# Cross-attention on one core: stacks in two transfers with long rows, first maxima through ScalarE's queue, weights by columns, a later second x

## The chip, the core and the metric

One NeuronCore of a Trainium2 chip runs the whole kernel in one launch. The metric is device time in microseconds, lower is better. Its engines are TensorE (PE), VectorE (DVE), ScalarE (ACT), GpSimd (POOL) and SyncE (SP), which here only issues transfers; 16 DMA engines move the data.

## The reference

16 sequences of 512 queries and 512 context rows, width 512, 16 heads of 32, all float32:

```python
Q = split_heads(query @ Wq.T + bq); K = split_heads(key @ Wk.T + bk); V = split_heads(value @ Wv.T + bv)
scores = einsum('bhqd,bhkd->bhqk', Q, K) / sqrt(32)
scores = where(mask == 0, -1e9, scores)
attn = softmax(scores)
out = einsum('bhqk,bhkd->bhqd', attn, V).reshape(B, 512, 512) @ Wo.T + bo
x = out + query
return (x - mean) / sqrt(var + 1e-5) * ln_g + ln_b
```

## The kernel before

**Units.** A group is four heads of one sequence (64 groups), a unit is one group with one block of 128 keys or queries (256 units). All engines step through the same y, from -15 (the prologue) to 257. In unit y TensorE does the shifted scores of unit y, the plain scores of unit y + 6, the context of unit y - 1 and half each of two projection tiles (Q, K, V or O, of 128 columns or rows). `Plan.SLOT` and `FIRST_SLOT` say which tile stands in which unit.

**Precision by halves.** Every float32 product is made of rounded high parts (hi) and remainders (lo): hi*hi + hi*lo + lo*hi. For the scores that is done in one matmul of 96 rows: `q_stack` holds per head the rows hi, lo, hi (32 each), `k_stack` hi, hi, lo. Rows 96 and 97 hold the negated maxima's parts on the Q side and -1 on the K side, for the shifted scores.

**The way of a Q or K tile.** TensorE's projection; eviction as hi (`evacuate`, L722, ScalarE, some by VectorE) and lo (`finish_tile`, L886, VectorE); SyncE stores both to DRAM (`keep_halves`, L403) and loads them from there into the stack, three transfers of 32 partitions each (`stack`, L416). The next eviction into the same buffer waits for `hi_kept`. TensorE's first score of a group waits for `q_stacked` and `k_stacked` (L121).

**The way of the maxima.** VectorE's `row_max` (L857) over four units; GpSimd splits them (`split_max`, L568); VectorE turns them; SyncE stores 16 KB (`store_maxes`, L429) and loads them as two rows of `q_stack` (`load_maxes`, L438). The group's first shifted scores wait for that (L1133).

**Sums.** GpSimd adds the four units' probs of a group (`add_probs`, `add_half`), TensorE sums over partitions (`sum_probs`, L1172).

**The prologue.** Dummy matmuls (L1090) ahead of the first data; Wk's and Wq's first 128 columns, then c and x of sequence 0, then the other 384 columns of each; `make_weights` (L315) splits 128 columns of a weight; GpSimd makes the later ones in units -7 to -4 (`MAKE`). Sequence 1's x is loaded in unit -2 behind `scratch(1, ...)`, 2 MB of split weights that go to DRAM, and cast in units -1 and 0 (`CASTS`, L62), split by GpSimd in units 0 and 1 (`SPLITS`).

What sets the order is the order written out per engine; each queue is served in order. On SyncE, unit by unit (L447 to L508), a wait holds up all that is issued behind it.

Of the kernel before, what the change touches and what calls it, by code (L numbers as in the profile page):

```python
# [39 lines left out]
DUMMIES = 9  # L40
# [4 lines left out]
STACKED = 3 * FULL  # L45
# [3 lines left out]
class Plan:  # L49
# [11 lines left out]
                   -12: ((1, 2), (1, 3))}  # L61
    CASTS = {15: ((1, 0), (1, 1)), 0: ((1, 2), (1, 3)), 3: ((0, 0), (0, 1)),  # L62
# [53 lines left out]
    def casts(self, y, when):  # L116
        if y in self.FIRST_CASTS:
            return [(0, use, t) for use, t in self.FIRST_CASTS[y]]
        seq = y // UPS + (2 if y % UPS > 8 else 1)
        return [(seq, use, t) for use, t in when.get(y % UPS, ())] if 0 < seq < NB else []  # L120
# [64 lines left out]
def xattn_program(nc, x, xT, cT, mask, WqT, WkT, WvT, WoT, bq, bk, bv, bo, ln_g, ln_b, out):  # L185
    w_scratch = nc.dram_tensor("w_scratch", (2 * NG, P, 2, NK, P), FP32, kind="Internal").ap()
    stack_scratch = nc.dram_tensor("stack_scratch", (2, KEPT, 2, P, L), FP32, kind="Internal").ap()
    max_scratch = nc.dram_tensor("max_scratch", (2, HG, 2, HG, NC, D), FP32, kind="Internal").ap()
    with ExitStack() as ctx:
# [53 lines left out]
        def sem(name):  # L243
            return ctx.enter_context(nc.semaphore(name))

        wv_loaded, wk_loaded, wq_loaded, wo_loaded = (
            sem("wv_loaded"), sem("wk_loaded"), sem("wq_loaded"), sem("wo_loaded"))
        wk_first, wq_first = sem("wk_first"), sem("wq_first")
# [91 lines left out]
        def _(sp):  # L340
# [51 lines left out]
            first, others = slice(0, P), slice(P, H)  # L392
            load_weight(WkT, probs[:, 0], wk_first, first)
            load_input(0, 0)
            load_weight(WqT, probs[:, 1], wq_first, first)
# [3 lines left out]
            load_weight(WqT, probs[:, 1], wq_loaded, others)  # L399
            load_weight(WkT, probs[:, 0], wk_loaded, others)  # L400
# [28 lines left out]
            def store_maxes(g):  # L429
                sp.wait_ge(max_turned, g + 1)  # L430
# [7 lines left out]
            def load_maxes(g):  # L438
                sp.wait_ge(max_stored, FULL * (g + 1))
                for part in range(2):  # L440
                    row = q_stack[3 * D + part:3 * D + part + 1, g % SS * HG:(g % SS + 1) * HG, :]
                    sp.dma_start(
                        row.bitcast(FP32).rearrange("p h (c b i) -> p (h c) b i", c=NC, b=HG),
                        max_scratch[g % 2, :, part:part + 1].rearrange("b a h c i -> a (h c) b i")
                    ).then_inc(max_loaded[g % SS], FULL)

            for y in range(START, END):  # L447
# [46 lines left out]
                if at == 13 and 0 < seq < NB - 1 or y == -2:  # L494
                    load_input(seq + 1, 1)
# [21 lines left out]
        def _(pool):  # L517
# [12 lines left out]
                                    ALU.mult).then_inc(consts_made, 1)  # L530

# [87 lines left out]
            for y in range(START, END):  # L619
                if y in PLAN.MAKE:  # L620
                    make_weights(pool, nc.gpsimd, PLAN.MAKE[y])
# [23 lines left out]
                if y == -4:  # L645
                    low_weights(probs[:, 2], wv_hi[:, :, :], wv_lo[:, :, :], wv_split)
                    pool.wait_ge(wv_split, 2)
                    nc.gpsimd.memset(k_stack[3 * D:3 * D + 2, :, :].bitcast(FP32),
                                     -1.0).then_inc(minus_ones, 1)
                    pool.wait_ge(minus_ones, 1)  # L650
# [27 lines left out]
        def _(act):  # L678
# [90 lines left out]

            act.wait_ge(consts_made, 5)  # L770
# [43 lines left out]
        def _(dve):  # L814
# [8 lines left out]
            dve.wait_ge(wk_first, FULL)  # L823
# [3 lines left out]
            dve.wait_ge(wq_first, FULL)  # L827
# [10 lines left out]
            def prologue(y):  # L838
                if y == -9:
                    dve.wait_ge(wq_loaded, FULL)  # L840
                    nc.vector.tensor_scalar(probs[:, 1, :, P:H], probs[:, 1, :, P:H], SCALE, None,
# [3 lines left out]
                if y == -8:  # L845
                    dve.wait_ge(wk_loaded, FULL)
# [160 lines left out]
            for y in range(START, END):  # L1007
# [80 lines left out]
        def _(pe):  # L1088
# [111 lines left out]
            def projection(tile, half):  # L1200
                kind, seq, n = tile
                cols = slice(n * P, (n + 1) * P)
                if half == 0:
# [19 lines left out]
                    elif kind == "V" and seq == 0:  # L1223
                        pe.wait_ge(wv_split, 2)
# [4 lines left out]
                elif kind == "O":  # L1229
                    pe.wait_ge(ctx_split, (seq + 1) * NG)  # L1230
                elif n == 0 and kind in "QK" and seq == 0:
# [19 lines left out]
                if kind in "QK":  # L1251
# [105 lines left out]
```

## Time and profile before

| | us |
|---|---|
| median of 3 runs | 1653.2 (1650.05 to 1654.37) |
| the profiled execution | 1651.66 |
| its span, first to last instruction | 1649.9 |
| mean granted TensorE clock | 0.988 |
| busy: PE, ACT, POOL, DVE | 1600.0, 1342.0, 1382.3, 1173.4 |
| hardware DMA queue, share of 16 engines' span | 67.8% |

A busy time is a sum over the span. What ends the kernel is read from the chain of waits, which is followed back from the last instruction, and stage by stage from the windows; the time to landing of a transfer counts from its issue and holds the queueing too.

### The profile page before, as it was taken

The page shows a single profiled execution, that of the slowest core. Times are in us where ns is not written, and L with a number is a line of the kernel's source. Part 1 is how long each engine was busy: PE and PEld are TensorE (multiplying, and loading weights), DVE is VectorE, ACT ScalarE, POOL GpSimd, SP SyncE. Part 2 cuts the span into 40 slices and gives each one's busy share as a digit, 9 for nine tenths or more (in the row PEclk, how much of TensorE's full clock was granted, in tenths as well). Part 3 has the DMA queues.
Part 4 walks back from the last instruction along what each step waited for, and adds up shares of the span by engine and source line. Part 5 has one row for each costly group of instructions (what it writes and reads, how often), then busy time and mean ns, then how long its engine had stood idle before and what let it go on. Part 6 is the DMA issues. An engine that isn't in the chain of part 4 may idle for free.

```text
span 1649.9 us, 25793 instructions
## 1 busy us (share of the span) xinstructions
PE 1600.0 (97%) x7985; PEld 1027.3 (62%) x7985; DVE 1173.4 (71%) x2870; ACT 1342.0 (81%) x1550; POOL 1382.3 (84%) x862
## 2 busy tenths in 40 slices
PE   8799999999999999999999999999999999999976
PEld 6446666666666666666666666666666666666633
DVE  5457776767777777776767777776777777677675
ACT  4478898888988888798888989888798888979773
POOL 2377899898998989899898989989899898989754
PEclk9899999999999999999999999999999999999989
DMA  8777686785867777586676768677586767758401
GB/s 280 244 205 220 162 246 180 216 230 159 242 179 226 199 201 226 162 246 194 213 217 169 242 164 246 185 212 228 164 251 167 232 193 206 227 158 249 124 16 64
DMA packets 198537, 327.60 MB, mean 199 GB/s; under 512 B 39296, under 2 KB 41344, under 8 KB 198400
## 3 DMA queue, kind: packets, MB, share of 16 engines
q1 hardware_dynamic: 198400, 325.94, 67.8%
q8 instruction: 65, 1.06, 0.3%
q14 instruction: 72, 0.59, 0.1%
HBM read 236.72 MB, written 89.13 MB: 198 GB/s over the span
## 4 chain that ended last, share of the span: by engine, by line
PE 88%; DMA 4%; DVE 2%; POOL 2%; ACT 2%; issue 2%; SPq 0%; DVEq 0%; POOLq 0%; ACTq 0%
PE proj_bank L1257 42%; PE ctx_bank L1156 14%; PE exp_banks L1140 13%; PE ring L1124 13%; PE ring L1177 3%; DMA stack_scratch<-qk_hi 2%; POOL total L557 1%; PE ring L1186 1%; ACT probs L718 1%; DVE ring L868 1%; DMA x_raw<-xT_dram 0%; POOL total L565 0%; ACT qk_hi L743 0%; DMA max_scratch<-max_turns 0%; DMA q_stack<-stack_scratch 0%
## 5 line engine op out<-in xcount | busy, mean ns | idle before, releaser
L868 DVE CUSTOM_DVE_ANT_0 ring<-ring,bias 128x512 f32<-128x512 f32 x1024 | 690.0, 710 | 317.5 <-PE ring L1124 317.1
L718 ACT ACTIVATE probs<-exp_banks 128x1024 f32<-128x1024 f32 x512 | 524.2, 1024 | 203.2 <-PE exp_banks L1140 198.4
L688 ACT CAST exp_banks<-biasT 128x1024 f32<-128x1024 bf16 x507 | 515.7, 1017 | 23.2 <-ACT probs L718 0.4
L1124 PE MATMUL ring<-k_stack,q_stack 96*128 96x512 f32 x1024 | 331.7, 401 | 6.6 <-DVE maxes L868 3.4
L1140 PE MATMUL exp_banks<-q_stack,k_stack 98*128 98x512 f32 x1024 | 327.3, 401 | 7.1 <-DVE exp_banks L959 6.2
L565 POOL TENSOR_TENSOR total<-total,probs 128x1024 f32<-128x1024 f32 x124 | 294.6, 2399 | 9.4 <-POOL total L557 0.4
L557 POOL TENSOR_TENSOR total<-total,probs 128x2048 f32<-128x2048 f32 x62 | 285.9, 4612 | 8.9
L557 POOL TENSOR_TENSOR total<-probs 128x2048 f32<-128x2048 f32 x62 | 285.6, 4606 | 0.1
L1156 PE MATMUL ctx_bank<-probs,v 128*32 128x512 f32 x2048 | 274.5, 608 | 4.1 <-DVE recipT L940 4.1
L1124 PEld LDWEIGHTS ring<-k_stack,q_stack 96*128 96x128 f32 x1024 | 194.5, 190 | 66.2 <-DVE maxes L868 17.2
L1140 PEld LDWEIGHTS exp_banks<-q_stack,k_stack 98*128 98x128 f32 x1024 | 193.2, 190 | 60.6 <-DVE exp_banks L959 7.8
L1257 PE MATMUL proj_bank<-x_hi,w_tile 128*128 128x512 f32 x480 | 158.9, 407 | 0.0
L1257 PE MATMUL proj_bank<-c_hi,w_tile 128*128 128x512 f32 x480 | 157.9, 405 | 0.4 <-DVE qk_lo L912 0.2
L868 DVE DVE_READ_ACCUMULATOR2_ANT maxes<- 128x1 f32 x1024 | 144.2, 141 | 0.0
L1257 PEld LDWEIGHTS proj_bank<-x_hi,w_tile 128*128 128x128 f32 x480 | 89.9, 190 | 68.9 <-DVE qk_lo L912 25.2
L1257 PEld LDWEIGHTS proj_bank<-c_hi,w_tile 128*128 128x128 f32 x480 | 89.1, 188 | 68.4 <-DVE qk_lo L912 50.9
L1257 PE MATMUL proj_bank<-wv_hi,c_hi 128*128 128x512 f32 x252 | 105.7, 419 | 9.2 <-ACT v L733 8.2
L609 POOL TENSOR_TENSOR rows<-rows,g_all 128x512 f32<-128x512 f32 x60 | 78.2, 1303 | 38.9 <-ACT rows L749 38.9
L535 POOL TENSOR_TENSOR x_lo<-x_raw,x_hi 128x512 fp32r<-128x512 f32 x60 | 76.3, 1294 | 37.3 <-ACT x_hi L768 37.3
L599 POOL TENSOR_TENSOR ctx_lo<-recipT,ctx_hi 128x512 fp32r<-128x512 f32 x60 | 77.1, 1285 | 31.6 <-ACT ctx_hi L761 31.2
L1257 PE MATMUL proj_bank<-wo_hi,ctx_hi 128*128 128x512 f32 x240 | 100.3, 418 | 0.0
L1156 PEld LDWEIGHTS ctx_bank<-probs,v 128*32 128x32 f32 x2048 | 40.6, 108 | 95.6 <-issue 92.3
(161 smaller groups left out, 2311.3 us busy)
## 6 DMA issues: line engine op xcount, KB each, us to landing
w_tile<-w_scratch SPq DMA_DIRECT2D x240, 256.0 KB, 3.2
k_stack<-stack_scratch SPq DMA_DIRECT2D x192, 256.0 KB, 4.6
q_stack<-stack_scratch SPq DMA_DIRECT2D x192, 256.0 KB, 6.6
stack_scratch<-qk_lo SPq DMA_DIRECT2D x128, 256.0 KB, 2.9
stack_scratch<-qk_hi SPq DMA_DIRECT2D x124, 256.0 KB, 2.5
c_raw<-cT_dram SPq DMA_DIRECT2D x64, 256.0 KB, 3.6
x_raw<-xT_dram SPq DMA_DIRECT2D x64, 256.0 KB, 4.6
rows<-x_dram SPq DMA_DIRECT2D x64, 256.0 KB, 4.9
```

The costliest lines, as they stand in the source:

```text
L535: nc.gpsimd.tensor_tensor(lo[:, t], landing(use, t), hi[:, t].bitcast(FP32), ALU.subtract).then_inc(lo_split, 1)
L557: nc.gpsimd.tensor_tensor(total[:, :, :], first, probs[:, u % PS], ALU.add).then_inc(adds, 1)
L565: nc.gpsimd.tensor_tensor(total[:, heads], total[:, heads], probs[:, u % PS, heads], ALU.add).then_inc(adds, 1)
L599: nc.gpsimd.tensor_tensor(ctx_lo[:, g % CS], recipT[:, :, :].rearrange("p a q -> p (a q)"), ctx_hi[:, g % CS].bitcast(FP32), ALU.subtract) ...
L609: nc.gpsimd.tensor_tensor(rows[:, n % NC], rows[:, n % NC], g_all[:, :], ALU.mult).then_inc(row_scaled, 1)
L688: nc.scalar.copy(exp_banks[:, 2 - 2 * wave:4 - 2 * wave, :], biasT[:, kc:kc + 1, :].to_broadcast([P, 2, L])).then_inc(seeded, 1)
L718: nc.scalar.activation(probs[:, u % PS, 2 - 2 * wave:4 - 2 * wave, :], exp_banks[:, 2 - 2 * wave:4 - 2 * wave, :], ACT.Exp).then_inc(exps, 1)
L868: nc.vector.tensor_tensor_reduce(out=ring[:, n % 2], in0=ring[:, n % 2], in1=bias[:, c], scale=1.0, scalar=LOWEST, op0=ALU.subtract, op1=A ...
L1124: nc.tensor.matmul(ring[:, n % 2], q_stack[0:3 * D, at, c * P:(c + 1) * P], k_stack[0:3 * D, at, :], start=True, stop=True).then_inc(ring_ ...
L1140: mm = nc.tensor.matmul(exp_banks[:, h], k_stack[0:3 * D + 2, at, kc * P:(kc + 1) * P], q_stack[0:3 * D + 2, at, :], start=False, stop=Tru ...
L1156: mm = nc.tensor.matmul(ctx_bank[h * D:(h + 1) * D, 0], v[:, m % VS, col:col + D], probs[:, u % PS, h], start=kc == 0, stop=kc == NC - 1)
L1257: mm = nc.tensor.matmul(bank(tile), a, b, start=m == 0, stop=m == len(parts) - 1)
```

## The change

It does this, in the order of the code:

- 18 dummy matmuls for 9.
- `stack_scratch` is laid out [32, 4 heads x 512], so that one row of the scratch is one row of a stack (8 KB). A kept half is stored through a view [4 heads, 32, 512]. A stack is loaded in two transfers: the hi half doubled, to 64 partitions, from a source repeated twice, issued as soon as hi is kept; and the lo half. This holds for all 64 groups.
- Weights arrive in columns 0 to 127, 128 to 255 and 256 to 511, each with its own semaphore; the last part is asked for after the first kept K tile (Wk) and the second kept Q tile (Wq); GpSimd scales that part of Wq.
- Masks of sequence 0 and Wv are loaded one unit later, in parts.
- The store and the two loads of group 0's maxima are issued by ScalarE in unit -2; SyncE leaves group 0 out.
- Sequence 1's x is loaded ahead of `scratch(1, ...)`, cast by ScalarE and split by GpSimd in units 1 and 2.
- GpSimd's memset of the -1 rows goes to its start; the second half add of group 0 goes to VectorE in unit 4.
- V tile 0 of sequence 0 takes its products with `wv_lo` last, and waits for `wv_lo` in its second half only.

The diff's core:

```diff
-DUMMIES = 9
+DUMMIES = 18
-STACKED = 3 * FULL
+STACKED = 2 * FULL
...
+    SECOND_CASTS = {1: ((1, 0), (1, 1)), 2: ((1, 2), (1, 3))}
+    SECOND_SPLITS = {1: ((1, 0), (1, 1)), 2: ((1, 2), (1, 3))}
...
+        if -1 <= y <= 2:
+            first = self.SECOND_CASTS if when is self.CASTS else self.SECOND_SPLITS
+            return [(1, use, t) for use, t in first.get(y, ())]
...
-    stack_scratch = nc.dram_tensor("stack_scratch", (2, KEPT, 2, P, L), FP32, kind="Internal").ap()
+    stack_scratch = nc.dram_tensor("stack_scratch", (2, KEPT, 2, D, HG * L), FP32,
+                                  kind="Internal").ap()
...
-            first, others = slice(0, P), slice(P, H)
+            cols = (slice(0, P), slice(P, 2 * P), slice(2 * P, H))
...
             def keep_halves(tile):
...
-                kept = stack_scratch[0 if tile[0] == "Q" else 1, g % KEPT]
+                kept = stack_scratch[0 if tile[0] == "Q" else 1, g % KEPT].rearrange(
+                    "a d (h n) -> a h d n", h=HG)
...
             def stack(kind, g):
...
-                sp.wait_ge(hi_kept[hi_place(i)[0]], FULL * (hi_place(i)[1] + 1))
-                sp.wait_ge(lo_kept[i % 2], FULL * (i // 2 + 1))
...
-                for part, src in enumerate((0, 1, 0) if kind == "Q" else (0, 0, 1)):
-                    sp.dma_start(
-                        dst[part * D:(part + 1) * D, g % SS * HG:(g % SS + 1) * HG, :].bitcast(FP32),
-                        kept[src].rearrange("(h d) n -> d h n", d=D)).then_inc(done[g % SS], FULL)
+                at = slice(g % SS * HG, (g % SS + 1) * HG)
+                twice = slice(0, 2 * D) if kind == "Q" else slice(D, 3 * D)
+                once = slice(2 * D, 3 * D) if kind == "Q" else slice(0, D)
+                sp.wait_ge(hi_kept[hi_place(i)[0]], FULL * (hi_place(i)[1] + 1))
+                sp.dma_start(dst[twice, at, :].bitcast(FP32),
+                             kept[0:1].to_broadcast([2, D, HG * L])
+                             ).then_inc(done[g % SS], FULL)
+                sp.wait_ge(lo_kept[i % 2], FULL * (i // 2 + 1))
+                sp.dma_start(dst[once, at, :].bitcast(FP32),
+                             kept[1]).then_inc(done[g % SS], FULL)
...
+                    if tile == ("K", 0, 0):
+                        load_weight(WkT, probs[:, 0], wk_cols[2], cols[2])
...
-                        load_input(0, 2, (1, 2, 3))
+                    if tile == ("Q", 0, 1):
+                        load_weight(WqT, probs[:, 1], wq_cols[2], cols[2])
+                        load_input(0, 2, (1,))
+                    if tile == ("K", 0, 1):
+                        load_input(0, 2, (2, 3))
                         load_weight(WvT, probs[:, 2], wv_loaded)
-                    if tile == ("K", 0, 1):
...
                 if y == -2:
+                    load_input(1, 1)
...
+            pool.wait_ge(consts_made, 7)
+            nc.gpsimd.memset(k_stack[3 * D:3 * D + 2, :, :].bitcast(FP32),
+                             -1.0).then_inc(minus_ones, 1)
...
+                if y == -6:
+                    pool.wait_ge(wq_cols[2], FULL)
+                    nc.gpsimd.tensor_scalar(probs[:, 1, :, 2 * P:H], probs[:, 1, :, 2 * P:H], SCALE,
+                                            None, ALU.mult).then_inc(wq_scaled, 1)
...
                         add_half(g, 0)
-                        add_half(g, 1)
+                        if g:
+                            add_half(g, 1)
...
+            def first_rows_of_maxes():
+                act.wait_ge(max_turned, 1)
+                nc.scalar.dma_start(max_scratch[0].rearrange("b a h c i -> (b a h c) i"),
+                                    max_turns[:, :]).then_inc(max_stored, FULL)
+                act.wait_ge(max_stored, FULL)
...
+                if y == -2:
+                    first_rows_of_maxes()
...
+                if y == 4:
+                    add_late_half(0, 1)
```

## Rows read from the trace of the kernel before

**Rows 1.** Windows by stage: stretch, length, busy us (x instructions) of each engine, PEclk, DMA

```profile
58.50:70.40 11.90, 3.76 (x16) 2.75 (x15) 2.81 (x8) 3.72 (x6) 2.49 (x2) 0.80 1.01 345
...
350.00:1550.00 1200.00, 1199.60 (x6095) 777.90 (x6092) 872.41 (x2168) 1026.35 (x1188) 1070.83 (x658) 1.00 0.71 205
```

**Rows 2.** Chain that ended last, 100 to 450 us: start, length, what

```profile
144.69 0.70 ACT qk_hi L743
...
243.37 0.69 ACT qk_hi L743
```

**Rows 3.** The page, part 3: packets and the hardware queue

```profile
DMA packets 198537, 327.60 MB, mean 199 GB/s; under 512 B 39296, under 2 KB 41344, under 8 KB 198400
...
q1 hardware_dynamic: 198400, 325.94, 67.8%
```

**Rows 4.** The page, part 6: issues, KB each, median us to landing

```profile
k_stack<-stack_scratch SPq DMA_DIRECT2D x192, 256.0 KB, 4.6
...
q_stack<-stack_scratch SPq DMA_DIRECT2D x192, 256.0 KB, 6.6
...
stack_scratch<-qk_lo SPq DMA_DIRECT2D x128, 256.0 KB, 2.9
...
stack_scratch<-qk_hi SPq DMA_DIRECT2D x124, 256.0 KB, 2.5
...
q_stack<-max_scratch SPq DMA_DIRECT2D x128, 8.0 KB, 2.1
...
stack_scratch<-v SPq DMA_DIRECT2D x4, 256.0 KB, 6.6
...
max_scratch<-max_turns SPq DMA_DIRECT2D x64, 16.0 KB, 2.7
```

**Rows 5.** Windows in the loop: stacks in flight, then loads of 128 rows

```profile
511.00:518.00 7.00, 7.00 (x39) 4.34 (x38) 5.33 (x13) 6.90 (x9) 4.81 (x7) 1.00 1.06 229
...
518.00:522.50 4.50, 4.50 (x24) 2.79 (x23) 4.46 (x12) 4.44 (x6) 4.34 (x5) 1.00 1.04 390
```

**Rows 6.** Chain that ended last, 0 to 110 us

```profile
8.39 5.46 PE proj_bank L1257 x12
...
14.61 2.75 PE ctx_bank L1257 x12
...
21.77 6.25 DMA q_stack<-stack_scratch
...
43.07 5.23 POOL k_stack L648
...
49.13 6.62 DMA max_scratch<-max_turns
...
59.42 7.77 DMA x_raw<-xT_dram
...
67.73 1.03 ACT probs L718
```

**Rows 7.** The page, part 5: exps and seeds (busy, mean ns of one, idle before)

```profile
L718 ACT ACTIVATE probs<-exp_banks 128x1024 f32<-128x1024 f32 x512 | 524.2, 1024 | 203.2 <-PE exp_banks L1140 198.4
...
L688 ACT CAST exp_banks<-biasT 128x1024 f32<-128x1024 bf16 x507 | 515.7, 1017 | 23.2 <-ACT probs L718 0.4
```

**Rows 8.** Timeline of POOL, 0 to 100 us: start, length, instruction

```profile
19.98 0.61 POOL L322 CAST wo_hi<-probs 128x512 fp32r<-128x512 f32 x1 [17.72 <-DVE wo_lo L324]
...
66.80 2.49 POOL L535 TENSOR_TENSOR x_lo<-x_raw,x_hi 128x512 fp32r<-128x512 f32 x2 [17.95 <-ACT x_hi L768]
...
79.52 4.58 POOL L557 TENSOR_TENSOR total<-probs 128x2048 f32<-128x2048 f32 x1
...
88.96 4.67 POOL L565 TENSOR_TENSOR total<-total,probs 128x1024 f32<-128x1024 f32 x2
```

**Rows 9.** Timeline of PE, 0 to 100 us

```profile
1.44 4.21 PE L1091 MATMUL exp_banks<-q_stack 128*128 128x512 f32 x9 [1.44 <-DVE q_stack L822]
...
58.52 0.73 PE L1140 MATMUL exp_banks<-q_stack,k_stack 98*128 98x512 f32 x2
```

More of the change, by code:

```diff
@@ L244, in sem @@
             return ctx.enter_context(nc.semaphore(name))
-        wv_loaded, wk_loaded, wq_loaded, wo_loaded = (
-            sem("wv_loaded"), sem("wk_loaded"), sem("wq_loaded"), sem("wo_loaded"))
-        wk_first, wq_first = sem("wk_first"), sem("wq_first")
+        wv_loaded, wo_loaded = sem("wv_loaded"), sem("wo_loaded")
+        wk_cols = [sem(f"wk_cols{n}") for n in range(3)]
+        wq_cols = [sem(f"wq_cols{n}") for n in range(3)]
         col_bias_loaded, bo_loaded = sem("col_bias_loaded"), sem("bo_loaded")
@@ L390, in store_row @@
                              ).then_inc(rows_stored[n % NC], FULL)
-            first, others = slice(0, P), slice(P, H)
-            load_weight(WkT, probs[:, 0], wk_first, first)
+            cols = (slice(0, P), slice(P, 2 * P), slice(2 * P, H))
+            load_weight(WkT, probs[:, 0], wk_cols[0], cols[0])
             load_input(0, 0)
-            load_weight(WqT, probs[:, 1], wq_first, first)
+            load_weight(WqT, probs[:, 1], wq_cols[0], cols[0])
             load_input(0, 1)
@@ L398, in _ @@
                 sp.dma_start(dst[:, :], src).then_inc(col_bias_loaded, FULL)
-            load_weight(WqT, probs[:, 1], wq_loaded, others)
-            load_weight(WkT, probs[:, 0], wk_loaded, others)
+            load_weight(WqT, probs[:, 1], wq_cols[1], cols[1])
+            load_weight(WkT, probs[:, 0], wk_cols[1], cols[1])
             load_input(0, 2, (0,))
@@ L438, in load_maxes @@
             def load_maxes(g):
+                if g == 0:
+                    return
                 sp.wait_ge(max_stored, FULL * (g + 1))
@@ L493, in _ @@
                     load_input(seq, 0)
-                if at == 13 and 0 < seq < NB - 1 or y == -2:
+                if at == 13 and 0 < seq < NB - 1:
                     load_input(seq + 1, 1)
@@ L530, in _ @@
                                     ALU.mult).then_inc(consts_made, 1)
+            pool.wait_ge(consts_made, 7)
+            nc.gpsimd.memset(k_stack[3 * D:3 * D + 2, :, :].bitcast(FP32),
+                             -1.0).then_inc(minus_ones, 1)
+            pool.wait_ge(minus_ones, 1)
             def split_lo(seq, use, t):
@@ L619, in _ @@
             for y in range(START, END):
+                if y == -7:
+                    pool.wait_ge(wk_cols[2], FULL)
+                if y == -6:
+                    pool.wait_ge(wq_cols[2], FULL)
+                    nc.gpsimd.tensor_scalar(probs[:, 1, :, 2 * P:H], probs[:, 1, :, 2 * P:H], SCALE,
+                                            None, ALU.mult).then_inc(wq_scaled, 1)
+                    pool.wait_ge(wq_scaled, 3)
                 if y in PLAN.MAKE:
@@ L646, in _ @@
                     low_weights(probs[:, 2], wv_hi[:, :, :], wv_lo[:, :, :], wv_split)
[L647 to L650, printed above, removed]
                 if y == 12:
@@ L768, in cast @@
                 nc.scalar.copy((c_hi, x_hi)[use][:, t], landing(use, t)).then_inc(hi_split, 1)
+            def first_rows_of_maxes():
[3 more added lines that the diff above has]
+                act.wait_ge(max_stored, FULL)
+                for part in range(2):
+                    row = q_stack[3 * D + part:3 * D + part + 1, 0:HG, :]
+                    nc.scalar.dma_start(
+                        row.bitcast(FP32).rearrange("p h (c b i) -> p (h c) b i", c=NC, b=HG),
+                        max_scratch[0, :, part:part + 1].rearrange("b a h c i -> a (h c) b i")
+                    ).then_inc(max_loaded[0], FULL)
             act.wait_ge(consts_made, 5)
@@ L822, in _ @@
             nc.vector.memset(q_stack[:, 0].bitcast(FP32), 1.0).then_inc(filled, 1)
-            dve.wait_ge(wk_first, FULL)
+            dve.wait_ge(wk_cols[0], FULL)
             make_weights(dve, nc.vector, ("K", 0, 0))
@@ L826, in _ @@
                 split_first(0, t)
-            dve.wait_ge(wq_first, FULL)
+            dve.wait_ge(wq_cols[0], FULL)
             nc.vector.tensor_scalar(probs[:, 1, :, 0:P], probs[:, 1, :, 0:P], SCALE, None,
@@ L839, in prologue @@
                 if y == -9:
-                    dve.wait_ge(wq_loaded, FULL)
-                    nc.vector.tensor_scalar(probs[:, 1, :, P:H], probs[:, 1, :, P:H], SCALE, None,
+                    dve.wait_ge(wq_cols[1], FULL)
+                    nc.vector.tensor_scalar(probs[:, 1, :, P:2 * P], probs[:, 1, :, P:2 * P], SCALE, None,
                                             ALU.mult).then_inc(wq_scaled, 1)
@@ L845, in prologue @@
                 if y == -8:
-                    dve.wait_ge(wk_loaded, FULL)
+                    dve.wait_ge(wk_cols[1], FULL)
                     make_weights(dve, nc.vector, ("K", 0, 1))
@@ L1223, in projection @@
                     elif kind == "V" and seq == 0:
-                        pe.wait_ge(wv_split, 2)
+                        pe.wait_ge(wv_split, 2 if n else 1)
                     elif n == 0:
@@ L1230, in projection @@
                     pe.wait_ge(ctx_split, (seq + 1) * NG)
+                elif tile == ("V", 0, 0):
+                    pe.wait_ge(wv_split, 2)
                 elif n == 0 and kind in "QK" and seq == 0:
@@ L1250, in projection @@
                         parts += [(wh, hi[:, t]), (wl, hi[:, t]), (wh, lo[:, t])]
-                if kind in "QK":
+                if kind in "QK" or tile == ("V", 0, 0):
                     last = 2 if n == 0 else 1
```

2 lines of the change are left out of this document (added).

## The prediction

> **What bounds the kernel now.** I read the page first, then the windows by stage, the chain and the waits of the head, and last the DMA view. In the loop TensorE has no room: from 350 to 1550 us it is busy 1199.6 of 1200.0 us [rows 1]. One group of four units takes a fourth of the step from one sequence to the next, (243.37 - 144.69) / 4 = 24.7 us [rows 2]. So nothing that only helps inside the loop can pay. What can be won lies in the head: 58.5 to 70.4 us has 3.76 us of matmul in 11.9 [rows 1]. The profiled execution took 1651.66 us, its span is 1649.9 (1.8 lie around it), and it is 1.5 us under the median of 1653.2. About 0.3%, 5 us, is what a measurement here can tell from no change.
>
> The DMA side has room on average only: the hardware queue is busy 67.8% of 16 engines' span for 325.94 MB [rows 3]. Of those, stacks and kept halves run in every group, not only in the head: 64 groups with six stack transfers (192 + 192) and four kept halves (128 + 124 + 4) of 256 KB [rows 4]. The diff rewrites all of these, though its title speaks of what is ahead of the loop. That decides my forecast.
>
> **The part in every group: how the new transfers are cut.** Before, a stack transfer has 32 rows of heads' dimensions as its outer count on both sides, and a kept half has 128 on both. The page counts 39296 packets under 512 B [rows 3]. Taking off 64 x 128 + 128 x 64 rows of 128 B of the maxima [rows 4] and 3 x 128 of the three bias columns leaves 22528; the 1408 transfers of the page's list make 16 each: every transfer of before was dealt out in 16 parts, one per engine, and each has an outer count that 16 divides. After, the doubled hi half (`kept[0:1].to_broadcast([2, D, HG * L])`, 512 KB) has an outer count of 2 at its source, and a kept half is written as [4 heads, 32, 512], outer count 4. If a transfer is dealt out along its outer count, beginning at the same engine each time, and the trace shows no case against either, the first runs on 2 engines and the second on 4 with these two among them, while the rest stand idle.
>
> The Trainium skill (DMA: Bandwidth & Descriptors, sections "Why a DMA increments its semaphore by 16 and not by 1" and "Rules for kernel authors") states this very rule: the split goes along the slowest dimension that is not 1, over the largest number up to 16 that divides it on both sides, and a leading zero-stride broadcast of c copies confines the transfer to c engines. By that rule these are 2 and 4 engines and the sum below holds; without it the first rival's holds. The 16 parts of each transfer of before agree with it, but no run here shows a smaller count yet.
>
> The price from rows. With plain loads in flight the 16 engines move 390 GB/s (518 to 522.5 us), 24.4 a piece; while three-part stacks run, 229 GB/s (511 to 518), 14.3 a piece, at a DMA share above 1 both times [rows 5]. These are my two bounds for one engine.
> - Doubled hi half: 262,144 B on each of two engines: 10.7 us at 24.4, 18.3 at 14.3. Two per group (Q, K).
> - Kept half: 65,536 B on each of four: 2.7 or 4.6 us. Four per group (hi and lo of a Q and a K tile).
> - Lo half into the stack: 32 rows on both sides, still 16 engines, 16,384 B each: 0.7 or 1.1 us. Two per group.
> - The rest (inputs, weights, rows out): 325.94 MB less 64 x (6 + 4) x 262,144 B = 158.2 MB, over 64 groups and 16 engines 154 KB: 6.3 us.
>
> For the most loaded engine a group then costs: all at the fast rate 21.4 + 10.8 + 1.4 + 6.3 = 39.9 us; everything of stacks and halves at the slow one 36.6 + 18.4 + 2.2 + 6.3 = 63.5. Q's pair writes partitions 0 to 31 and 32 to 63, K's 32 to 63 and 64 to 95. No row tells what either pair does, so between these ends I take one pair at each rate and the halves at the fast one: 18.3 + 10.7 + 10.8 + 2.2 + 6.3 = 48.3 us. The Trainium skill (SBUF — State Buffer, "Door 1: The DMA port swizzle") puts partitions 32 apart on the same DMA port and 64 apart on another one; by it Q's pair would share a port and K's not, which is this middle sum.
>
> All three are above TensorE's 24.7, so the bound passes from TensorE to two DMA engines. SyncE can't run ahead to smooth it: `stack` waits on `scored` of three groups back, and TensorE's next group of scores (two units later) waits for the stack. The two units between cost 12.4 us at the full clock; 12.4 + 18.3 + 10.7 + 2.2 = 43.6 us is a second, serial bound, and in it the halves and inputs fill the gap. With TensorE at the lower of its two clock levels after each wait (1.2 for 2.4 GHz; a dozen matmuls then take 5.46 us for 2.75 [rows 6]) the two units take at most 25 and the bound is 56. It does not change the choice.
>
> What isn't in the 63 steps: 1649.9 - 63 x 24.7 = 94 us (the first stack lands at 28.02 [rows 6], and the tail, which has almost no such transfers). So 94 + 63 x 48.3 + 3 around the span and to the median = 3140 us; ends 94 + 63 x 39.9 + 3 = 2611 and 94 + 63 x 63.5 + 3 = 4098.
>
> **The parts ahead of the loop**, priced as if the transfers stayed in 16 parts.
> - Dummies 9 to 18. Nine take 4.21 us and end at 5.65 [rows 9]; TensorE then idles to 8.39, and K's first dozen matmuls takes 5.46 us, at the lower clock level, where Q's takes 2.75 [rows 6]. Up to 2.7 us gained if the clock stays up; nine more at the slow spacing would end at 9.9 instead, 1.5 late. I take 2.
> - The -1 rows' memset (5.23 us on the chain) goes from just ahead of the first maxima's split [rows 6] to GpSimd's start: 5.2 gained. Cover: GpSimd's first weights come at 19.98 [rows 8]; if they came earlier, it would cost what it overlaps.
> - First maxima through ScalarE's queue. The store took 6.62 us behind SyncE's transfers [rows 6], the median one 2.7 [rows 4]: 3.9 gained, nothing if the engines are full anyway (both queues share the 16). ScalarE waits about 3 us in unit -2; behind it stand V 0's eviction, which TensorE's V 2 waits for, and the first seeds. All of it is before the first shifted scores, which need the maxima in any case: 0.
> - Second x: its four transfers end at 67.19, and ScalarE's first exp, whose scores end at 59.25 [rows 9], waits behind the casts until 67.73 [rows 6]. 8.5 gained. Its four casts go to units 1 and 2, and its four splits (2.49 us for two [rows 8]) now stand on GpSimd ahead of the first add of probs. ScalarE does two exps and two seeds of 1.02 us in a unit [rows 7], 12.3 us in units 0 to 2; with two evictions and four casts of some 0.57 (half a seed's width each) the last cast ends about 15.7 us after the first exp, and a split later the adds begin: 16.9 instead of 79.52 - 67.73 = 11.8 [rows 6, 8]. VectorE takes one half add, 4.67 / 2 = 2.3 off GpSimd [rows 8]: 2.8 given back in the end, since TensorE's `sum_probs(0)` waits for it.
> - Weights by columns: the last columns are asked for behind the kept K tile and now scaled on GpSimd. Q 2's make can come up to 3 us after TensorE wants it: 0 to -3, I take -2.
> - Two issues for three per stack on SyncE: 0, as its queue waits for other engines, not they for its issues.
>
> Sum: 2 + 5.2 + 3.9 + 8.5 - 2.8 - 2 = 14.8 us.
>
> **Rivals.**
> 1. The transfers stay in 16 parts (the hardware or the building of the instruction cuts an inner dimension, or swaps the two outer ones). Then the loop is as before and the head pays: 1653 - 15 = 1638 us. Its point: whether the outer count of 2 is what gets dealt out. For it speaks that every transfer so far was in 16 parts; against it, that every one of them had an outer count that allowed it. 0.12, faster.
> 2. Only the kept halves are confined (the repeated source is spread after all). An engine's group is 10.8 + 6.3 + 1.57 MB at 229 GB/s = 6.9, together 24.0 us, beside TensorE's 24.7: it nearly holds, but evictions wait for `hi_kept` and each wait pushes TensorE. 2 us per group less the head's gain: some 1765 us. 0.03, slower.
> 3. 16 parts, but the gain ahead is given back, by GpSimd's later adds and late weights together: 1650 us. 0.03, same.
>
> **How the numbers follow.** Forecast 0.82, rivals 0.12, 0.03, 0.03. The time is that of the forecast, 3140. The range from 2400 to 4100 takes in both ends of one engine's rate, with room below for long rows that move faster than the 24.4 of 2 KB rows; it holds nearly all of the 0.82 and leaves the rivals out. Faster 0.12, same 0.03, slower 0.82 + 0.03 = 0.85.
>
> **What would show it.** Right: TensorE idle at the scores' line, released by `q_stack` or `k_stack` transfers, some 20 us in every group; k_stack and q_stack landing at 10 us and more where 4.6 and 6.6 stand now [rows 4]; the same bytes with a DMA share far under 67.8%, GB/s about half; a granted clock well under 0.99. Wrong: GB/s in the loop as now and TensorE full from 150 us on; then the head alone counts, and its first exp should come near 50 us. A group of 40 or 63 us would mean the mechanism is right and one engine's rate mis-sized.

## The result, and the profile after

The changed kernel took 3085.5 us, median of 4 runs, beside 1651.6 of the kernel before: a ratio of 1.8634 with the interval 1.8590 to 1.8678. Its profiled execution took 3088.5 us with a span of 3086.7. With the prediction's 97 us for what isn't in the 63 steps, a step takes (3085.5 - 97) / 63 = 47.4 us, where the forecast had 48.3.

The windows of the kernel after, first the stretch that answers to [rows 1], then the end of one stall, the work behind it, and two microseconds within that work (columns as there):

```profile
350.00:1550.00 1200.00, 709.19 (x3176) 457.33 (x3174) 457.21 (x1135) 542.50 (x624) 557.35 (x350) 0.78 0.34 106
...
1040.00:1054.00 14.00, 0.00 (x0) 0.00 (x0) 0.00 (x0) 0.00 (x0) 0.00 (x0) 0.50 0.13 52
1056.00:1085.00 29.00, 27.99 (x139) 18.17 (x139) 16.70 (x43) 22.12 (x27) 20.02 (x11) 0.95 0.54 160
1068.00:1070.00 2.00, 2.00 (x17) 1.03 (x17) 1.84 (x5) 1.91 (x3) 2.00 (x2) 1.00 0.03 8
```

TensorE works 709 of 1200 us, and the DMA side is less busy than before, not more: 0.34 for 0.71, at half the GB/s. The second line shows why both are idle at once. For 14 us no compute engine does anything, the granted clock is at the lower of its levels (0.50), and the DMA share is 0.13: two of 16 engines, at 52 / 2 = 26 GB/s each. The last line shows the reverse: TensorE works at the full clock, and with a share of 0.03 even those two engines are mostly idle for 2 us.

The page of the kernel after: the engines' busy time, the lines that answer to [rows 3], its chain's shares, and ScalarE's eviction of Q and K tiles:

```profile
PE 1798.4 (58%) x7994; PEld 1151.3 (37%) x7994; DVE 1179.4 (38%) x2871; ACT 1349.2 (44%) x1550; POOL 1375.9 (45%) x862
...
DMA packets 155816, 327.56 MB, mean 106 GB/s; under 512 B 32416, under 2 KB 35488, under 8 KB 143392
...
q1 hardware_dynamic: 155376, 325.88, 33.4%
...
DMA 59%; PE 15%; issue 12%; SPq 9%; DVE 4%; ACT 1%; POOL 0%; ACTq 0%; DVEq 0%; POOLq 0%
...
L773 ACT ACTIVATE qk_hi<-proj_bank,bk_s 128x512 fp32r<-128x512 f32 x32 | 22.0, 687 | 369.3 <-DMA stack_scratch<-qk_hi 337.8
```

The bytes are the same. The packets under 512 B give the parts again. Less the maxima's 16384 and the biases' 384, 15648 are left; transfers are now 1408 - 128 + 2 = 1282. If 128 doubled halves are cut in 2 and 256 kept halves in 4, and the other 898 in 16, that is 256 + 1024 + 14368 = 15648, to the packet.

TensorE's longest waits in the kernel after (total, times, longest, us):

```profile
PE proj_bank L1305 <- DVE qk_lo L956: 632.2, 49, 26.1
PE ring L1170 <- DMA q_stack<-stack_scratch: 288.6, 18, 26.8
PE proj_bank L1305 <- DMA w_tile<-w_scratch: 227.1, 16, 18.9
```

The scores wait for the stack 18 times. More often TensorE waits at a projection whose bank isn't free, since the eviction before it waits for a kept half, or for a weight tile. Both are other transfers behind the pairs. One group in the chain of the kernel after (start, length, what):

```profile
1028.07 26.06 DMA stack_scratch<-qk_hi
...
1060.88 7.84 DMA max_scratch<-max_turns
...
1073.60 26.32 DMA q_stack<-stack_scratch
```

The issues of that group's pairs on SyncE's timeline of the kernel after (start, length, instruction):

```profile
1021.18 0.79 SPq L433 DMA_DIRECT2D k_stack<-stack_scratch  x1
...
1023.09 0.56 SPq L433 DMA_DIRECT2D q_stack<-stack_scratch  x1
...
1029.84 7.00 SPq L420 DMA_DIRECT2D stack_scratch<-qk_lo  x1
...
1070.81 0.67 SPq L433 DMA_DIRECT2D k_stack<-stack_scratch  x1
```

A pair is the doubled hi half, K's or Q's. The two are issued at 1021 and 1023. The kept half issued at 1028 is in the queue behind them and lands at 1054. Then ScalarE and VectorE evict, and SyncE, whose queue is served in order, issues the halves, rows and inputs, sends the maxima out and waits for them (7.84 us for the median 2.7 of [rows 4]). Only behind that, at 1071, come the next pairs, 49.6 us after the last. TensorE works beside this (27.99 of the 29 us from 1056 to 1085) and is not on the chain between the pairs. Transfers and engines take turns, and in this group SyncE's queue sets them. Its waits in the kernel after, over all groups (total, times, longest, us):

```profile
SPq L416 <- ACT qk_hi L773: 596.4, 69, 30.0
SPq L457 <- DMA max_scratch<-max_turns: 292.5, 46, 15.5
...
SPq L433 <- PE exp_banks L1186: 80.4, 26, 8.1
```

The first is the wait for a tile's eviction, which itself often waits for a kept half; the second is for the store of the maxima; the third, the wait of `stack` for `scored`, is the one that the prediction had named.

### The profile page after: what moved, and what is told of

It is laid out like the page before. It is cut to its first block, busy times and chain, and to the rows that moved or that the text cites. A ratio compares the mean times of both kernels' runs of the same rounds, so it can differ in the third digit from the quotient of the medians.

```text
span 3086.7 us, 25681 instructions
## 1 busy us (share of the span) xinstructions
PE 1798.4 (58%) x7994; PEld 1151.3 (37%) x7994; DVE 1179.4 (38%) x2871; ACT 1349.2 (44%) x1550; POOL 1375.9 (45%) x862
## 3 DMA queue, kind: packets, MB, share of 16 engines
q1 hardware_dynamic: 155376, 325.88, 33.4%
## 4 chain that ended last, share of the span: by engine, by line
DMA 59%; PE 15%; issue 12%; SPq 9%; DVE 4%; ACT 1%; POOL 0%; ACTq 0%; DVEq 0%; POOLq 0%
DMA q_stack<-stack_scratch 16%; DMA stack_scratch<-qk_hi 16%; DMA w_tile<-w_scratch 12%; PE proj_bank L1305 8%; DMA max_scratch<-max_turns 6%; DMA q_stack<-max_scratch 4%; DMA stack_scratch<-qk_lo 3%; PE ring L1170 2%; PE exp_banks L1186 2%; SPq L437 2%; SPq L433 2%; SPq L361 2%; DVE qk_lo L956 1%; PE ctx_bank L1202 1%; ACT qk_hi L773 1%
## 5 line engine op out<-in xcount | busy, mean ns | idle before, releaser
L1170 PE MATMUL ring<-k_stack,q_stack 96*128 96x512 f32 x1024 | 369.0, 441 | 315.4 <-DMA q_stack<-stack_scratch 288.6
L1305 PE MATMUL proj_bank<-c_hi,w_tile 128*128 128x512 f32 x480 | 193.0, 485 | 508.9 <-DVE qk_lo L956 282.5
L1186 PE MATMUL exp_banks<-q_stack,k_stack 98*128 98x512 f32 x1024 | 365.2, 441 | 80.7 <-DMA q_stack<-max_scratch 70.1
L1170 PEld LDWEIGHTS ring<-k_stack,q_stack 96*128 96x128 f32 x1024 | 218.2, 215 | 389.0 <-issue 271.1
L1305 PEld LDWEIGHTS proj_bank<-c_hi,w_tile 128*128 128x128 f32 x480 | 111.1, 235 | 585.2 <-DVE qk_lo L956 322.2
L1186 PEld LDWEIGHTS exp_banks<-q_stack,k_stack 98*128 98x128 f32 x1024 | 211.5, 212 | 156.5 <-DMA q_stack<-max_scratch 89.9
L1305 PE MATMUL proj_bank<-x_hi,w_tile 128*128 128x512 f32 x480 | 175.3, 445 | 23.7 <-DVE qk_lo L956 23.5
L1305 PEld LDWEIGHTS proj_bank<-wv_hi,c_hi 128*128 128x128 f32 x252 | 53.7, 213 | 351.7 <-DVE qk_lo L956 328.8
L773 ACT ACTIVATE qk_hi<-proj_bank,bk_s 128x512 fp32r<-128x512 f32 x32 | 22.0, 687 | 369.3 <-DMA stack_scratch<-qk_hi 337.8
L956 DVE SCALAR_TENSOR_TENSOR qk_lo<-proj_bank,bk_s,qk_hi 128x512 fp32r<-128x512 f32 x62 | 46.5, 751 | 357.4 <-ACT qk_hi L773 356.4
```

Source lines behind the costliest of these rows:

```text
L956: nc.vector.scalar_tensor_tensor(out=qk_lo[:, i % 2], in0=bank(tile), scalar=b_, in1=hi_half(i).bitcast(FP32), op0=ALU.add, op1=ALU.subtra ...
L1170: nc.tensor.matmul(ring[:, n % 2], q_stack[0:3 * D, at, c * P:(c + 1) * P], k_stack[0:3 * D, at, :], start=True, stop=True).then_inc(ring_ ...
L1186: mm = nc.tensor.matmul(exp_banks[:, h], k_stack[0:3 * D + 2, at, kc * P:(kc + 1) * P], q_stack[0:3 * D + 2, at, :], start=False, stop=Tru ...
L1305: mm = nc.tensor.matmul(bank(tile), a, b, start=m == 0, stop=m == len(parts) - 1)
```

## The experiments

**e1: everything but the stacks.** The changed kernel with the old scratch layout, kept halves and three-part stacks.

```diff
-STACKED = 2 * FULL
+STACKED = 3 * FULL
...
+                for part, src in enumerate((0, 1, 0) if kind == "Q" else (0, 0, 1)):
+                    sp.dma_start(
+                        dst[part * D:(part + 1) * D, g % SS * HG:(g % SS + 1) * HG, :].bitcast(FP32),
+                        kept[src].rearrange("(h d) n -> d h n", d=D)).then_inc(done[g % SS], FULL)
```

> The changed kernel with the scratch layout, the kept halves and the three-part stacks of before; all else of the change stays. Theory (the new stack and keep transfers are dealt out to 2 and 4 engines, and that is the whole loss): the loop is back at 24.7 us a group and the head pays, about 1638 us, TensorE full from 150 us on. Rival (the loss comes from the other edits, such as the later casts or the ScalarE queue): it stays within 5% of 3085 us.

1656.3 us (10 runs) beside 1651.2: ratio 1.0033 (1.0014 to 1.0052). The rival falls; the 1638 us were missed. The loop is full again (window):

```profile
350.00:1550.00 1200.00, 1197.62 (x6072) 776.78 (x6072) 871.18 (x2162) 1024.09 (x1185) 1069.21 (x656) 1.00 0.71 205
```

So the whole loss sits in the stack part, and what is left of the change gains nothing. Its head, in the chain of e1:

```profile
51.44 6.25 DMA max_scratch<-max_turns
...
58.38 4.82 DMA q_stack<-max_scratch
```

and on its timelines of VectorE, GpSimd and ScalarE:

```profile
3.61 4.21 DVE L327 CAST wo_hi<-probs 128x512 fp32r<-128x512 f32 x1 [2.23 <-DMA probs<-WkT_dram]
...
2.32 5.22 POOL L548 MEMSET k_stack<- 2x6144 f32 x1
...
50.15 0.20 POOL L592 CAST max_parts<-maxes 128x16 fp32r<-128x16 f32 x1 [2.21 <-DVE maxes L906]
...
81.59 4.54 POOL L577 TENSOR_TENSOR total<-probs 128x2048 f32<-128x2048 f32 x1
...
90.94 3.40 POOL L585 TENSOR_TENSOR total<-total,probs 128x1024 f32<-128x1024 f32 x1
...
64.02 1.02 ACT L742 ACTIVATE probs<-exp_banks 128x1024 f32<-128x1024 f32 x1 [2.04 <-PE exp_banks L1180]
```

The first exp comes at 64.02, 3.7 us before the 67.73 of [rows 6]; GpSimd's adds, which released TensorE next, end at 94.34, 0.7 after the 93.63 of [rows 8]. The profiled execution of e1 took 1652.0 us, its fastest run and 0.4 over that of the kernel before, so the 5 us between the medians can't be found in these rows.

**e2: the stacks alone.** The kernel before with the new layout, keeps and two-part stacks.

```diff
+                kept = stack_scratch[0 if tile[0] == "Q" else 1, g % KEPT].rearrange(
+                    "a d (h n) -> a h d n", h=HG)
...
+                sp.dma_start(dst[twice, at, :].bitcast(FP32),
+                             kept[0:1].to_broadcast([2, D, HG * L])
+                             ).then_inc(done[g % SS], FULL)
```

> The kernel before with the stack part alone. Theory: some 3100 us, as the changed kernel, plus the head's gain that is missing here; the count of closing packets says 2 and 4 engines again. Rival (the loss needs the head's edits): near 1652 us.

3087.9 us (one run), as the whole change. Together with e1 this closes the question of the part. The page's packets under 512 B, added up as above, say 2 and 4 engines again (32385, one more than the sum); in e1, e3, e4 and e6 the same sum, with each transfer's own count, comes out to the packet.

**e5: the transfers by themselves.** Ahead of the kernel before, SyncE issues twelve transfers, each waited for before the next. Its total time holds them and isn't of interest.

```diff
+            def shot(n, dst, src):
+                sp.dma_start(dst, src).then_inc(probe, FULL)
+                sp.wait_ge(probe, FULL * n)
...
+            shot(2, stack_rows(0, 2 * D), twice_over)
+            shot(3, stack_rows(D, 3 * D), twice_over)
...
+            shot(6, stack_rows(2 * D, 3 * D), long_rows[0])
+            shot(7, stack_rows(2 * D, 3 * D), small.rearrange("(h d) n -> d h n", d=D))
```

> The kernel before with twelve transfers ahead of everything on SyncE, each waited for before the next: a fill of 128 rows of 2 KB; the doubled pair to partitions 0-63 and to 32-95, both twice (512 KB, outer count 2 at the source); 32 rows of 8 KB; the same 32 partitions in rows of 2 KB; 64 rows of 8 KB without repetition (512 KB); the fill again; a half stored with outer count 4, with 128, with 4 again. It measures the disputed price alone. Two engines at the fast rate: 10.7 us and some 2 of fixed time, 12.7 for either pair. If two partitions 32 apart hinder each other: about 20 for 0-63 and 12.7 for 32-95 (my sum's 18.3 and 10.7). 64 rows on 16 engines: 2.3 at 229 GB/s and 2, 4.3. Outer count 4: 2.7 to 4.6 and 2; 128: 2.7. Rival (all 16 engines serve the pair): 4 to 5 for the pairs too.

SyncE's timeline of e5; each transfer lasts until the next one's start:

```profile
0.72 0.38 SPq L397 DMA_DIRECT2D probs<-cT_dram  x1
...
3.40 0.71 SPq L397 DMA_DIRECT2D probs<-cT_dram  x1
...
21.27 0.68 SPq L397 DMA_DIRECT2D probs<-cT_dram  x1
...
34.02 0.52 SPq L397 DMA_DIRECT2D probs<-cT_dram  x1
...
52.14 0.61 SPq L397 DMA_DIRECT2D probs<-cT_dram  x1
...
64.64 0.36 SPq L397 DMA_DIRECT2D probs<-cT_dram  x1
...
67.80 0.33 SPq L397 DMA_DIRECT2D probs<-cT_dram  x1
...
70.67 0.54 SPq L397 DMA_DIRECT2D probs<-cT_dram  x1
...
75.41 0.35 SPq L397 DMA_DIRECT2D probs<-cT_dram  x1
...
78.08 0.60 SPq L397 DMA_DIRECT2D stack_scratch<-probs  x1
...
83.86 0.34 SPq L397 DMA_DIRECT2D stack_scratch<-probs  x1
```

`twice_over` is the doubled source of a pair, shots 2 and 3 are Q's and K's pair (4 and 5 again), 6 and 7 the same 256 KB in rows of 8 and of 2 KB, and 8 is the control: 512 KB into partitions 0 to 63 as in Q's pair, from 64 rows without a repeat. A 256 KB fill of 128 rows takes 3.40 - 0.72 = 2.68 us. Q's pair (partitions 0 to 63) takes 17.87 and 18.12, K's (32 to 95) 12.75 and 12.50, the control 4.74; 32 rows of 8 KB take 3.16 and the same bytes in 2 KB rows 2.87; a kept half with outer count 4 takes 5.78. Of these some 2 us are fixed, by estimate: the fill's 16 KB per engine take 0.7 of its 2.68 at 24.4 GB/s. That leaves 15.9 for Q's pair, 10.7 for K's and about 4 for a half (4.7 by the 56 GB/s below). The windows of e5 inside the two pairs and a kept half:

```profile
4.00:20.00 16.00, 1.65 (x4) 0.73 (x3) 0.00 (x0) 0.00 (x0) 0.00 (x0) 1.00 0.12 32
22.00:33.00 11.00, 0.00 (x0) 0.00 (x0) 0.00 (x0) 0.00 (x0) 0.00 (x0) 1.00 0.12 45
...
79.00:83.00 4.00, 0.00 (x0) 0.00 (x0) 0.00 (x0) 0.00 (x0) 0.00 (x0) 1.00 0.23 56
```

The shares are 2 / 16 for a pair and near 4 / 16 for the half. The two engines move 32 GB/s for partitions 0 to 63 and 45 for 32 to 95, each pair alone in the queue. The Trainium skill (DMA: Bandwidth & Descriptors, "Rules for kernel authors") has a leading repeat of c copies confine a transfer to at most c engines; the share of 0.12 agrees. The Trainium skill (SBUF — State Buffer, "Door 1: The DMA port swizzle") puts partitions 32 apart on the same port; that Q's pair is the slower one agrees.

**e3: kept halves on all engines.** Each half in four transfers of 32 rows; the pairs as in the change.

```diff
+                for h in range(HG):
+                    sp.dma_start(kept[0, h], hi_half(i)[h * D:(h + 1) * D].bitcast(FP32)).then_inc(
+                        hi_kept[hi_place(i)[0]], FULL)
```

> The changed kernel with each kept half stored in four transfers of 32 rows (16 engines each) for one with outer count 4; the doubled hi half still has outer count 2. By the sum with Q's pair at the slow rate: 48.3 - 10.8 + 2.7 = 40.2 us a group, 2630 us. With both pairs at the fast rate: 32.6 us for the engine, 35 for the serial bound, 2200 to 2300 us. Rival (rows of 8 KB are slow in themselves, on any number of engines): about 3000 us, as only the halves of 2 KB rows change.

2943.9 us (one run), (2943.9 - 97) / 63 = 45.2 us per group: a miss, and nearer the rival's time. The rival's reason falls all the same, by e5's 3.16 us for rows of 8 KB on 16 engines. Four halves off the two engines gain 2.2 us per group, not the 8 that the engine's sum gives (10.8 less 2.7 spread). Chain and waits of e3:

```profile
995.62 26.90 DMA q_stack<-stack_scratch
...
1036.06 28.41 DMA w_tile<-w_scratch
```

```profile
PE proj_bank L1308 <- DVE qk_lo L959: 629.7, 30, 23.9
PE ring L1173 <- DMA q_stack<-stack_scratch: 280.8, 18, 24.2
```

A weight tile, spread over 16 engines and issued just behind the two pairs, lands only after 28.41 us (median 3.2 in the kernel before). By the packet sum it has 16 parts, one per engine, so two of them stand behind the pairs. The same goes for the halves that e3 spreads, and the waits are about as long as in the changed kernel. The 28.41 lie near e5's 15.9 + 10.7 + 2, but e5's rates are not what ran here. At the end of that stall (window of e3) the two engines move 52 GB/s, as in the stall above:

```profile
1057.00:1064.00 7.00, 0.00 (x0) 0.00 (x0) 0.00 (x0) 0.00 (x0) 0.00 (x0) 0.50 0.13 52
```

In another stall of the changed kernel, from 658 to 664 us, they move 40. Why the two engines move 40 to 52 there, where Q's pair alone ran at 32, stays open.

**e4: the hi half doubled by two transfers.** Two times 32 rows of 8 KB for the pair; the kept halves stay on four engines.

```diff
+                for start in (twice.start, twice.start + D):
+                    sp.dma_start(dst[start:start + D, at, :].bitcast(FP32),
+                                 kept[0]).then_inc(done[g % SS], FULL)
```

> The changed kernel with the doubled hi half as two transfers of 32 rows of 8 KB (16 engines each); kept halves still have outer count 4. By the sum the most loaded engine has 10.8 + 6.9 + 6.3 = 24.0 us a group beside TensorE's 24.7: 1700 to 1900 us, waits for kept halves ahead of the evictions. Halves at the slow rate: 31.6 us, some 2090 us. Rival (8 KB rows slow in themselves): above 2500 us.

2031.7 us (one run), 30.7 per group: over the 1700 to 1900, near the figure with halves at the slow rate. The pairs are 3085.5 - 2031.7 = 1053.8 of the loss, 16.7 us per group; the halves alone still cost 6 per group against the old stacks. TensorE's longest wait in e4:

```profile
PE proj_bank L1305 <- DVE qk_lo L956: 147.2, 70, 5.8
```

**e6: long rows, nothing confined.** e3's and e4's edits together.

> The changed kernel with every stack transfer and every kept half on 16 engines: hi doubled by two transfers of 32 rows of 8 KB, kept halves in four transfers of 32 rows. The only difference to the version with the old stacks is then the length of the rows (and more issues on SyncE). Theory (the engine count is the loss, the row length nothing): within 8 us of 1656. Rival (long rows are slow): above 1700. Rival (long rows are what pays in the head): under 1648.

1808.9 us (one run): a miss. The page of e6:

```profile
PE 58%; SPq 15%; DMA 13%; issue 6%; DVE 5%; ACT 3%; POOL 1%; ACTq 0%; DVEq 0%; POOLq 0%
...
k_stack<-stack_scratch SPq DMA_DIRECT2D x192, 256.0 KB, 4.7
q_stack<-stack_scratch SPq DMA_DIRECT2D x192, 256.0 KB, 7.0
...
stack_scratch<-qk_hi SPq DMA_DIRECT2D x496, 64.0 KB, 2.2
```

The transfers land as in [rows 4] (4.6, 6.6), so rows of 8 KB gain nothing here. But 12 more issues per group, about 0.44 us each on SyncE's timeline (four in 1.76 us), make SyncE's issuing 15% of the chain, and the kernel takes 156 us more than the one before (1653.4), 2.5 per group. The two lines that issue the split halves, L419 and L423, are 5% and 4% of the page's chain, 2.6 us per group. No run adds issues and nothing else. My expectation had counted the issues as free.

**e7: the memset in twelve pieces** (on e1).

```diff
+            for n in range(SS * HG):
+                nc.gpsimd.memset(k_stack[3 * D:3 * D + 2, n, :].bitcast(FP32),
+                                 -1.0).then_inc(minus_ones, 1)
```

> The changed kernel with the old stacks, and GpSimd's memset of the -1 rows cut into twelve of 512 columns. In the version with one memset (2.32 to 7.54 us) VectorE's first cast, 0.43 us before the change, lasts 4.1 and ends just behind it. Theory (VectorE's cast waits for the running GpSimd instruction): in pieces of some 0.45 us the cast ends by 5 us, and TensorE's 1.0 us wait for c_lo at 10 us is gone. Rival (the cast waits for its data): it ends at 7.8 as before. Total time within 3 us of 1656 either way, as later waits take the place.

1654.6 us (one run) beside 1653.4, not told apart from e1. Its VectorE timeline answers what the time can't:

```profile
3.56 0.49 DVE L327 CAST wo_hi<-probs 128x512 fp32r<-128x512 f32 x1 [2.18 <-DMA probs<-WkT_dram]
```

The cast is 0.49 us for 4.21 in e1, the rival falls, and the prologue's third dozen of matmuls starts at 15.39 for 17.30.

**e8: second x cast where it was** (on e1): the two lists of units 1 and 2 are taken out; x is still loaded ahead of the weights' store.

```diff
-        if -1 <= y <= 2:
-            first = self.SECOND_CASTS if when is self.CASTS else self.SECOND_SPLITS
-            return [(1, use, t) for use, t in first.get(y, ())]
```

> The changed kernel with the old stacks and the second x cast in units -1 and 0 and split in 0 and 1, as before the change (its load stays early). Theory (what the head gains is given back because GpSimd's adds of the first group start behind the moved splits: first exp at 64.0 for 67.7, but adds end at 94.3 for 93.6): adds start some 4.7 us earlier, 1651 to 1652 us. Rival (TensorE's or SyncE's later waits decide): no change from 1656.

1649.8 us (12 runs) beside 1653.4, ratio 0.9975 (0.9964 to 0.9987), against e1's 1.0033, each beside its own runs of the kernel before: the intervals are apart, so moving the casts and splits costs some 0.6%. GpSimd's adds in e8:

```profile
75.95 4.59 POOL L574 TENSOR_TENSOR total<-probs 128x2048 f32<-128x2048 f32 x1
```

They start 5.6 us before e1's 81.59, though the first exp is at 65.13 for 64.02.

**e9: first maxima through SyncE again** (on e8), and **e10: nine dummies again** (on e8).

```diff
-                if y == -2:
-                    first_rows_of_maxes()
```

> The version with the old stacks and the casts back (1649.8 us), with group 0's maxima stored and loaded by SyncE again. Theory (the 16 engines are full at that time, so the queue does not matter: the store took 6.25 us on ScalarE's queue, 6.62 before): within 2 us of that version. Rival (a queue of its own saves what I put down, 3.9 us): 1653 to 1654.

```diff
-DUMMIES = 18
+DUMMIES = 9
```

> The same version with nine dummy matmuls again. K's first dozen then runs at the lower clock level, 5.46 us for some 2.75. Theory (a later wait, for Wq's last columns, takes the place of what is won there): within 1.5 us of 1649.8. Rival (the 2.7 us reach the end): 1652 to 1653.

1651.9 and 1652.0 us (12 runs each) beside 1654.0, ratios 0.9986 (0.9973 to 1.0000) and 0.9982 (0.9966 to 0.9997): neither is told apart from e8. In e9 the store takes 6.24 us on SyncE's queue, in e8 6.47 on ScalarE's: the queue gave the store nothing.

**e12: the last weight columns asked for early** (on e8), ahead of the first mask; and **e11: the same with the memset in pieces.**

```diff
             load_weight(WkT, probs[:, 0], wk_cols[1], cols[1])
+            load_weight(WkT, probs[:, 0], wk_cols[2], cols[2])
+            load_weight(WqT, probs[:, 1], wq_cols[2], cols[2])
```

> The same version with the last columns of both weights asked for ahead of the first mask, as in the kernel before; GpSimd still scales Wq's. Theory (TensorE's 4.5 us wait for Q 2's weights at 33 us comes from these columns standing behind stacks and kept halves): the wait goes, 1646 to 1648 us. Rival (the engines are full from 19 to 55 us and only the order changes, so the first stack is late by as much): 1649 to 1651.

> The same version with early columns and the memset in twelve pieces, so that VectorE's first cast is not held up. Theory: as the one with early columns, and up to 1 us less for TensorE's wait for c_lo: 1645 to 1648 us, under both kernels. Rival (the head is bound by the bytes): 1649 to 1651.

e12: 1646.3 us (12 runs) beside 1654.0, ratio 0.9961 (0.9944 to 0.9977). The scaling that started at 30.61 in e8 starts at 21.64, TensorE's 4.5 us wait for Q 2's weights is gone, and the first exp is at 62.05 for 65.13. By time alone e12 isn't told apart from e8, as the intervals overlap. e11: 1646.5 us (8 runs) beside 1654.0, ratio 0.9947 (0.9928 to 0.9966), first exp at 60.66. It is 0.5% under the kernel before, with an interval clear of 1; from e12 it isn't told apart. So the ideas ahead of the loop were worth about 0.5%, without the stacks and with three of their own costs removed. Of the three, only the moved casts and splits show in the time by themselves.

## Why the prediction was right, and where it was wrong

**The cut along the outer count: shown.** Two and four engines stand in e5's windows and in the packet sum, and e1 and e2 put the whole loss there. Rivals 1 and 3 (16 parts) fall, and so does rival 2, as the pairs are confined too; e4 is its kernel.

**The bound: wrong.** The prediction put the most loaded engine's sum (48.3) above the serial one (43.6): the two DMA engines were to be busy all the time, and their work to give the step. But they stand idle at times (1068 to 1070 us), and e3 took 8 us off their sum and gained 2.2. Nor do measured rates give the sum back: by e5's it is 15.9 + 10.7 + 4 x 4 + 2.2 + 6.3 = 51.1, and by the 26 GB/s per engine late in the stall, as an estimate, 20.2 + 10.1 + 1.3 + 5.9 = 37.5. So 47.4 beside 48.3 is luck in its last step: a right number out of the wrong sum.

What the runs show in its place is the second, serial kind of bound, transfers and engines by turns, but not with the prediction's terms. Its serial sum with e5's rates, 12.4 + 15.9 + 10.7 + 2.2 + 2 fixed = 43.2, lies near e3's 45.2; yet in the chain of the kernel after TensorE has 15%, 7.3 us per group, and not the 12.4 of two units. DMA has 59% (28.9 us per group; the maxima's store and load 10%, 4.9, are in it), SyncE's issuing 9% (4.4). The kept half that lands behind the pairs (1028 to 1054 above) is on the path too, so the halves don't just "fill the gap". And `stack` waiting for `scored`, the reason given for SyncE not running ahead, is 80.4 us of SyncE's waits, beside 596.4 for evictions and 292.5 for the store of the maxima. The low clock, which the prediction priced at up to 12.6 us and then set aside though its 56 is above 48.3, makes TensorE's busy time 1798.4 for 1600.0 us, 3.1 per group. How much of that is on the path, and how the 47.4 divide to the end, stays open.

**The rates.** Alone (e5), Q's pair has 18.3 predicted and 15.9 measured, K's 10.7 and 10.7; a half has 2.7 taken and about 4 to 4.7 measured, near the slow end of 4.6. Q slow and K fast, the choice made, holds there. In the loop it isn't shown: the two engines move 52 GB/s late in the stalls above, and 40 in another, which is more than Q's pair alone (32).

**The signs.** DMA share (33.4% for 67.8%), GB/s (106 for 199) and clock (0.775 for 0.988) came as said, and so did TensorE's idle time, (3086.7 - 1798.4) / 63 = 20.4 us per group, though not its place. The wait at the scores' line came only 18 times in 63 groups (288.6 us); the 632.2 behind evictions come from the same pairs, one transfer further, by the chain above. I had named `hi_kept` only for rival 2. That rival's price was low as well: 2 us per group and 1765 us, where e4 shows 6 and 2031.7.

**The head: wrong.** 14.8 us of gain were forecast there; e1 shows a loss of 5.
- Memset, 5.2: in the chain of [rows 6] it is 5.23 long and has one releaser, but VectorE's last maximum of that group, in VectorE's timeline of the kernel before, ends at 47.54, only 0.76 us before the memset's 48.30:

```profile
47.40 0.14 DVE L868 DVE_READ_ACCUMULATOR2_ANT maxes<- 128x1 f32 x1
```

  So 0.8 was to be had. Next late is VectorE itself, and in e1 later still: the split starts at 50.15 for 48.35.
- Its new place cost what I had checked only against GpSimd's own work: VectorE's cast beside it took 4.21 for 0.43 us, and that held back the weights' low part and K's first dozen.
- Dummies, 2: the third dozen of the prologue starts at 17.56 before, 17.30 in e1 and 15.39 in e7. The 2 us are there, at that point, once the cast is free; no run shows them in the time.
- Maxima's store, 3.9: 6.25 us in e1 for 6.62. "Nothing if the engines are full anyway" was the case (the DMA share in those 6.25 us is 1.05); I took the other.
- Second x, 8.5: e1's first exp waits for the maxima's load (58.38 + 4.82) and the scores behind it, so all the head's gains together came to 3.7 at that point.
- Given back, 2.8: the adds end 25.9 us after the first exp before, 30.3 in e1, thus 4.4. They start 17.6 after it (16.9 predicted), and the half add took 3.40 for the 2.3 I had.
- Weights, -2: TensorE waits 2.8 us for Q 2's low part in e1, 4.5 in e8, near and beyond my end of -3. That is the wait itself; what of it reaches the end isn't shown.

## What to carry to other kernels

Before a transfer's shape is changed, read its outermost count on both sides: here a leading repeat of 2 gave the whole transfer to two engines, and later transfers with a part on those two waited behind it, even spread ones. Of a step on the chain, ask how long before its end the next-late engine was done; that, not its length, is what moving it can give (0.8 of 5.2 us here). And a split that spreads a transfer adds issues (e6): price them on the issuing engine's own timeline.

## What was not expected of the hardware

- **A memset stalls a cast.** GpSimd's memset of 2 partitions (2.32 to 7.53 us in the changed kernel) and VectorE's 128x512 float32 cast (3.68 to 7.81) end within 0.3 us of each other; without it the cast takes 0.43, beside twelve small ones 0.49. The Trainium skill (SBUF — State Buffer, "Who interferes with whom") has the two engines share a port pair that one holds for a whole instruction; e1 and e7 agree with it.
- **An issue can be held.** One issue on SyncE, 0.4 to 0.6 us as a rule, took 14.08 in the changed kernel's prologue, 16.00 in its loop and 7.00 in the rows above; SyncE's issuing is 9% of its chain. They stand beside the pairs, but no run here took that alone.
- **A pair's rate, alone and in the loop.** The same 512 KB on the same number of engines took 17.87 us into partitions 0 to 63 and 12.75 into 32 to 95 (e5), as expected. That two engines move 52 GB/s in the loop's stalls, where each pair alone ran at 32 or 45, was not; the cause stays open.
